# Eight-head graph attention on one core: the output projection moved from the third to the second step of each pair on TensorE

## The chip, the cores and the metric

The kernel runs on one core of a Trainium2 chip. The metric is the device time of one execution in microseconds (us). Every timed number is the median of some runs; a profiled execution is one more run, read by the hardware profiler, with a time of its own.

## The reference

A stack of four graph layers over x (16 batches, 512 nodes, 64 channels) and one 512 x 512 matrix `adj`. After each layer comes `x = layernorm(x + layer(x))`. The change lies in the second layer, graph attention with eight heads of 128 channels. Its core:

```python
def gat_layer(x, graph, W, b):
    h = x @ W
    s = jnp.einsum('bnd,bmd->bnm', h, h) * graph
    s = jnp.where(s == 0.0, NEG_INF, s)
    a = jax.nn.softmax(s, axis=2)
    return jnp.einsum('bnm,bmd->bnd', a, h) + b
heads = jax.vmap(lambda W, b: gat_layer(flow_x, graph, W, b))(Wh, bh)
cat = jnp.moveaxis(heads, 0, 2).reshape(B, N, H * D)
x = jax.nn.leaky_relu(cat, negative_slope=0.01)
out = gat_layer(x, graph, W_out, b_out)
```

The 1024 concatenated channels go through a leaky ReLU and meet `W_out` (1024 x 64). That product, `x @ W_out`, is what the change moves; the kernel adds it up over the heads.

## The kernel before

**Stages.** Layer 0 (three message-passing steps), the eight heads, the outer attention layer, a graph convolution, a last attention layer, and the output. Each engine runs its own instruction list in order, and semaphores (`h_...`) tie the lists together. The loop of the heads is the function `heads_pe` on TensorE and `heads_dve`, `heads_act` and `heads_pool` on the others; it takes well over half of the time.

**Pairs and steps.** Two heads of one batch are a pair; there are 64 pairs (`PAIRS`), four for each batch. The loop counts steps g, with `i, t = divmod(g, 4)`: i is the pair whose scores are made, and t = 0..3 is a tile of 128 of its 512 rows. The loop is a software pipeline: later stages of earlier pairs stand in the same step.

**What TensorE does in a step**, in the order of its list (h = 0, 1 are the two heads, each with its bank):

- Scores of pair i, tile t: three pairs of products, L954, L956 and L958, in row halves of the array (head 0 in rows 0 to 63, head 1 in rows 64 to 127), into banks 0 and 1. They first wait on `h_mx`, the count of row maxima that VectorE has taken from these two banks (L1320). L958 raises `h_S`, which releases that reduction.
- At t=3, the head products of pair i-2 (L967) into banks 6 and 7. They wait on `h_pxn`, `h_al` and `h_rrow`.
- Transposes (L753) of the probabilities of step g-2, four for each head, into banks 2 and 3.
- At t=1, the features of the next pair (L935, L936) into bank 7, and the transpose of the reciprocals (L753 out of `h_rc`).
- The weighted sum (L1014), in column halves of the array, into bank 4: row block 0 at t=3, blocks 1 and 2 at t=0, block 3 at t=1, where `h_av` is raised. At t=2 it has no part.
- The output projection of pair i-3 (L1024), also in column halves, into bank 5: `wo_all` times `zz` (the trace calls this tile `hf`, whose memory it shares). It waits on `h_lr`, the leaky ReLU of VectorE, and every fourth pair on `h_gev`, the copy of bank 5 by ScalarE.
- Once in four pairs, at t=0: the transposes of the next batch (`sides`), and in another pair the turned result of a batch (L1002).

**What VectorE does in a step**: two reductions (L1320) of the new scores; at t=2 the scaling of the weighted sum (L1328, raises `h_pxn`; the trace calls the tile `z`) and the low half of the next pair's features (L1306, `features_low`, raises `h_al`); at t=0 the two leaky ReLUs (L1332, raise `h_lr`); then two L1343 that make the argument of the exponential, and at t=0 a reciprocal (L1350). A product of fp32 operands is two MATMUL instructions in the trace.

Of the kernel before, what the change touches and what calls it, by code (L numbers as in the profile page):

```python
# [24 lines left out]
PAIRS = B * HEADS // 2  # L25
# [17 lines left out]
def gnn_stack_program(nc, x, adj, iv, W1, b1, W2, b2, Wh, bh, Wo, bo, W_l2, W_l3, a_l3, bias_l3, out):  # L43
    with ExitStack() as ctx:
# [706 lines left out]
        def _(pe):  # L751
# [170 lines left out]
            def heads_pe():  # L922
# [20 lines left out]
                for g in range(HSTEPS + HTAIL):  # L943
                    i, t = divmod(g, T)
# [62 lines left out]
                    if 0 <= ia < PAIRS and parts:  # L1007
# [7 lines left out]
                                               pT_all[:, ia % 2, h, m, :], start=(m == 0), stop=(m == T - 1))  # L1015
                        if t == 1:
                            mm.then_inc(h_av, 1)
                    if t == 2 and 0 <= i - 3 < PAIRS:
                        ig = i - 3
                        pe.wait_ge(h_lr, 2 * ig + 2)  # L1020
                        if ig % 4 == 0 and ig >= 4:
                            pe.wait_ge(h_gev, ig // 4)
                        for h in range(2):
                            mm = pe.matmul(banks[5][h * D:(h + 1) * D, :], wo_all[:, ig % 4 * 2 + h, :], zz[:, h, :],  # L1024
                                           start=(ig % 4 == 0), stop=(ig % 4 == 3))
                        mm.then_inc(h_G, 1)

            heads_pe()
            attention(outer)

# [378 lines left out]
```

## Time and profile before

| | |
|---|---|
| median of three timed runs | 1623.73 us (1617.56 to 1633.45) |
| the profiled execution, its own time | 1592.92 us |
| its span | 1591.1 us |
| granted TensorE clock over the span | 0.933 of full speed |
| TensorE busy with products | 1459.0 us, 92% |
| VectorE busy | 1215.7 us, 76% |
| ScalarE busy | 1086.5 us, 68% |
| GpSimd busy | 473.9 us, 30% |

The span is that of the profiled execution, and 1.8 us of its time lie outside it. The busy shares are means over all stages; a change in one stage is judged by what ends last there. In a timeline, a row's time covers a run of instructions merged into one, and a bracket says how long the engine stood idle before it and who released it.

### The profile page before, as it was taken

To read this page: it belongs to the slowest core of one execution; us is meant where nothing else is said; L and a number is where in the kernel's file an instruction comes from. 1 tells how busy PE (TensorE), PEld (TensorE's weight loads), DVE (VectorE), ACT (ScalarE), POOL (GpSimd) and SP (SyncE) were. 2 spreads that over 40 slices of the span, in tenths; PEclk is the share of its full clock that TensorE was granted. 3 is DMA by queue.
4 is the path that set the end of the run, shared out by engine and by line. 5 is a ranking of instruction groups with operands and counts; after the bars stand their busy time and mean duration, and the time that the engine had idled before them with its cause. 6 is when DMAs were issued, how large, how long until landed. Compare 5 with 4: busy or idle time off the path is not lost.

```text
span 1591.1 us, 28218 instructions
## 1 busy us (share of the span) xinstructions
PE 1459.0 (92%) x8316; PEld 891.1 (56%) x8316; DVE 1215.7 (76%) x2906; ACT 1086.5 (68%) x2449; POOL 473.9 (30%) x1066
## 2 busy tenths in 40 slices
PE   6998589999999999999999999999899977599992
PEld 5666345555555554555555555555367756478882
DVE  3335688888888888888888888888478889666667
ACT  3212288888888888878887887888567753576772
POOL 1010233333333333333333333333155523300100
PEclk9999799999999999999999999999889988776876
DMA  7000000000000000000000000000000000000002
GB/s 145 14 1 0 0 14 21 15 21 22 19 17 21 21 15 21 22 17 19 22 21 15 21 21 21 15 21 21 14 1 1 1 1 1 1 1 1 0 1 53
DMA packets 41994, 27.11 MB, mean 17 GB/s; under 512 B 31616, under 2 KB 33152, under 8 KB 41856
## 3 DMA queue, kind: packets, MB, share of 16 engines
q1 hardware_dynamic: 39872, 24.79, 6.1%
q8 instruction: 65, 1.06, 0.3%
q10 hardware_dynamic: 1984, 0.66, 0.2%
q14 instruction: 73, 0.60, 0.1%
HBM read 23.08 MB, written 2.36 MB: 16 GB/s over the span
## 4 chain that ended last, share of the span: by engine, by line
PE 74%; DVE 8%; ACT 2%; issue 2%; POOL 0%; DVEq 0%; POOLq 0%; ACTq 0%
PE bank L753 22%; PE bank L1014 16%; PE bank L888 7%; PE bank L954 7%; PE bank L1024 4%; PE bank L967 4%; PE bank L958 4%; PE bank L956 4%; PE bank L859 2%; PE bank L867 1%; PE bank L869 1%; DVE sc L1320 1%; PE bank L858 1%; DVE X L1107 1%; PE bank L1002 1%
## 5 line engine op out<-in xcount | busy, mean ns | idle before, releaser
L705 ACT ACTIVATE pr<-ex,ng 128x512 f32<-128x512 f32 x512 | 366.2, 719 | 163.9 <-POOL ng L468 107.2
L1320 DVE CUSTOM_DVE_ANT_0 sc<-bank,A 128x512 f32<-128x512 f32 x512 | 332.8, 688 | 126.6 <-PE bank L958 126.3
L753 PE MATMUL bank<-ident,pr 128*128 128x128 f32 x2560 | 375.6, 287 | 1.8 <-ACT pT_all L679 0.8
L753 PEld LDWEIGHTS bank<-ident,pr 128*128 128x128 f32 x2560 | 285.0, 145 | 154.7 <-issue 133.3
L1343 DVE SCALAR_TENSOR_TENSOR ex<-sc 128x512 f32<-128x512 f32 x512 | 331.9, 690 | 0.0
L463 POOL TENSOR_SCALAR pb<-mx 128x2 f32<-128x2 f32 x256 | 124.8, 487 | 577.2 <-DVE mx L1320 575.5
L679 ACT COPY pT_all<-bank 128x512 f32<-128x512 f32 x512 | 271.1, 581 | 4.6 <-PE bank L753 3.1
L1014 PE MATMUL bank<-pT_all,xd 128*64 128x512 f32 x1024 | 261.6, 611 | 0.0
L954 PEld LDWEIGHTS bank<-x_st_all,hr 64*128 64x128 f32 x512 | 48.1, 184 | 211.2 <-issue 153.6
L888 PE MATMUL bank<-hb,pT_all 128*128 128x64 f32 x1024 | 144.5, 292 | 0.0
L888 PEld LDWEIGHTS bank<-hb,pT_all 128*128 128x128 f32 x1024 | 142.0, 215 | 0.0
L954 PE MATMUL bank<-x_st_all,hr 64*128 64x512 f32 x512 | 128.7, 499 | 7.0 <-DVE mx L1320 5.5
L464 POOL TENSOR_SCALAR pn<-mx 128x2 f32<-128x2 f32 x256 | 129.9, 507 | 0.0
L403 POOL TENSOR_SCALAR ng<-mx 128x1 f32<-128x1 f32 x128 | 53.5, 418 | 224.5 <-DVE mx L1231 203.2
L607 ACT COPY pT_all<-bank 128x512 f32<-128x512 f32 x128 | 74.9, 585 | 44.1 <-PE bank L753 43.9
L958 PE MATMUL bank<-x_st_all,hr 64*128 64x512 f32 x512 | 102.2, 395 | 0.0
L956 PE MATMUL bank<-x_st_all,hl 64*128 64x512 f32 x512 | 102.0, 395 | 0.0
L1014 PEld LDWEIGHTS bank<-pT_all,xd 128*64 128x64 f32 x1024 | 56.5, 135 | 76.5 <-issue 73.3
L705 ACT ACTIVATION_READ_ACCUMULATOR pr<-ex,ng 128x1 f32 x512 | 98.1, 192 | 0.0
L694 ACT ACTIVATE hf<-bank,bh_col 128x512 f32<-128x512 f32 x128 | 81.5, 694 | 6.6 <-PE bank L967 6.6
L1332 DVE SCALAR_TENSOR_TENSOR hf<-hf 128x512 f32<-128x512 f32 x128 | 82.4, 686 | 4.5 <-ACT hf L694 4.5
L468 POOL TENSOR_TENSOR ng<-pb,pn 128x2 f32<-128x2 f32 x256 | 75.7, 296 | 21.3
(167 smaller groups left out, 2124.0 us busy)
## 6 DMA issues: line engine op xcount, KB each, us to landing
hb<-rc_rows SPq DMA_DIRECT2D x128, 128.0 KB, 2.9
G<-in_x_dram SPq DMA_DIRECT2D x4, 512.0 KB, 9.4
X<-in_x_dram SPq DMA_DIRECT2D x4, 512.0 KB, 6.7
out_dram<-X SPq DMA_DIRECT2D x16, 128.0 KB, 2.2
A<-in_adj_dram SPq DMA_DIRECT2D x4, 256.0 KB, 4.6
rc_rows<-rrow SPq DMA_DIRECT2D x64, 4.0 KB
v_st_all<-in_L_gnn_Wh_dram ACTq DMA_DIRECT2D x4, 128.0 KB, 5.9
wo_all<-in_L_gnn_W_out_dram SPq DMA_DIRECT2D x1, 256.0 KB, 2.8
```

The source lines that it names most:

```text
L463: pool.tensor_scalar(pb[:, f, :], mx2[:, f, :], 0.0, GROW, ALU.is_equal, ALU.mult).then_inc(h_pb, 1)
L464: pool.tensor_scalar(pn[:, f, :], mx2[:, f, :], -GROW, None, ALU.mult).then_inc(h_pb, 1)
L679: act.copy(pT_all[:, iq % 2, h, :, tq * P:(tq + 1) * P], banks[2 + h][:, :].rearrange("p (m c) -> p m c", m=T)).then_inc(h_pt, 1)
L705: act.activation(pr[:, 2 * f + h, :], ex[:, 2 * f + h, :], ACT.Exp, bias=ng2[:, f, h:h + 1], scale=-GROW, accum_out=h_ls[:, i % 2, h, t:t ...
L753: return pe.transpose(to, of, ident[0:parts, 0:parts])
L888: mm = pe.matmul(banks[6 + slot][:, part * D:(part + 1) * D], pT[:, slot, m, part * P:(part + 1) * P], hb[:, slot, m, 0:D], start=(m == 0) ...
L954: pe.matmul(banks[h][:, :], hr[side[h], par, tile], xh[bp][side[h], :], start=True, stop=False)
L956: pe.matmul(banks[h][:, :], hl[side[h], par, tile], xh[bp][side[h], :], start=False, stop=False)
L958: pe.matmul(banks[h][:, :], hr[side[h], par, tile], xl[bp][side[h], :], start=False, stop=True)\
L1014: mm = pe.matmul(banks[4][h * D:(h + 1) * D, :], xd[:, ia // 4 % 2, m, 0, :], pT_all[:, ia % 2, h, m, :], start=(m == 0), stop=(m == T - 1))
L1320: dve.tensor_tensor_reduce(sc[:, 2 * f + h, :], banks[h][:, :], A[:, t, :], 1.0, LOWEST, ALU.mult, ALU.max, mx2[:, f, h:h + 1]).then_inc(h ...
L1343: dve.scalar_tensor_tensor(out=ex[:, 2 * f + h, :], in0=sc[:, 2 * f + h, :], scalar=0.0, in1=sc[:, 2 * f + h, :], op0=ALU.is_equal, op1=AL ...
```

## The change

The condition on L1018 says `t == 1` in place of `t == 2`. The two projection products of pair i-3 stand in TensorE's list directly behind row block 3 of the weighted sum, and no longer behind the transposes of the next step. The waits on `h_lr` and `h_gev` and the raise of `h_G` move with them. The number of instructions is the same, and the lists of all other engines are the same.

```diff
@@ -1015,7 +1015,7 @@
                                                pT_all[:, ia % 2, h, m, :], start=(m == 0), stop=(m == T - 1))
                         if t == 1:
                             mm.then_inc(h_av, 1)
-                    if t == 2 and 0 <= i - 3 < PAIRS:
+                    if t == 1 and 0 <= i - 3 < PAIRS:
                         ig = i - 3
                         pe.wait_ge(h_lr, 2 * ig + 2)
                         if ig % 4 == 0 and ig >= 4:
```

TensorE's list before the change, in an ordinary pair, from the transpose of the reciprocals at t=1 to the head products at t=3. A name before the arrow is the bank written, the names behind it are the operands, and the bracket holds the semaphores waited on.

```order
L753 MATMUL bank<-ident,h_rc 8x128 [waits h_z,h_rcp]
L1014 MATMUL bank<-pT_all,xd 64x512 x2
L954 MATMUL bank<-x_st_all,hr 128x512 [waits h_mx]
...
L753 MATMUL bank<-ident,pr 128x128 x3
L1024 MATMUL bank<-hf,wo_all 64x512 [waits h_lr]
L1024 MATMUL bank<-hf,wo_all 64x512
L954 MATMUL bank<-x_st_all,hr 128x512 [waits h_mx]
...
L958 MATMUL bank<-x_st_all,hr 128x512 x2
L967 MATMUL bank<-z,v_st_all 128x512 [waits h_rrow,h_al,h_pxn]
```

Here the projection stands between the transposes of t=2 and the scores of t=3.

The same stretch of TensorE's list with the change:

```order
L753 MATMUL bank<-ident,h_rc 8x128 [waits h_z,h_rcp]
L1014 MATMUL bank<-pT_all,xd 64x512 x2
L1024 MATMUL bank<-hf,wo_all 64x512 [waits h_lr]
L1024 MATMUL bank<-hf,wo_all 64x512
L954 MATMUL bank<-x_st_all,hr 128x512 [waits h_mx]
...
L753 MATMUL bank<-ident,pr 128x128 x3
L954 MATMUL bank<-x_st_all,hr 128x512 [waits h_mx]
...
L958 MATMUL bank<-x_st_all,hr 128x512 x2
L967 MATMUL bank<-z,v_st_all 128x512 [waits h_rrow,h_al,h_pxn]
```

The projection now stands ahead of the scores of t=2, and only transposes are left between the scores of t=2 and those of t=3.

VectorE's list at t=2, which is the same before and with the change:

```order
L1320 ISA sc,mx<-bank0,A 128x512 [waits h_S,h_ng]
L1320 ISA mx 128x1
L1320 ISA sc,mx<-bank1,A 128x512 [waits h_S]
L1320 ISA mx 128x1
L1328 TENSOR_TENSOR z<-bank4,hb 128x512 [waits h_Z,h_rcbc,h_av]
L1306 TENSOR_TENSOR hl<-bank7,hr 128x512 [waits h_ah]
```

Nothing moved here: the reductions, the scaling and the low half of the features stand behind the scores of t=2 (`h_S`) in one row.

## Rows read from the trace of the kernel before

**Rows 1.** The page: TensorE's busy time, and busy tenths and granted clock in 40 slices.

```profile
PE 1459.0 (92%) x8316; PEld 891.1 (56%) x8316; DVE 1215.7 (76%) x2906; ACT 1086.5 (68%) x2449; POOL 473.9 (30%) x1066
...
PE   6998589999999999999999999999899977599992
...
PEclk9999799999999999999999999999889988776876
```

**Rows 2.** Windows: stretch, its length, busy us (instructions) by engine, granted clock, DMA.

```profile
200.00:205.00 5.00, 4.51 (x21) 2.71 (x17) 2.76 (x7) 4.99 (x12) 1.42 (x6) 0.50 0.00 0
...
210.00:227.00 17.00, 14.66 (x94) 8.52 (x94) 14.25 (x36) 14.75 (x37) 7.10 (x18) 1.00 0.05 18
227.00:233.00 6.00, 5.23 (x33) 2.69 (x30) 4.74 (x10) 4.22 (x11) 0.61 (x3) 1.00 0.09 26
241.79:1118.39 876.60, 866.65 (x5156) 447.71 (x5154) 756.85 (x1755) 716.43 (x1724) 308.91 (x734) 1.00 0.06 19
```

**Rows 3.** Chain of work that ended last, one pair: start us, us, what.

```profile
601.88 1.87 PE bank L1014 x8
...
606.24 1.01 PE bank L1014 x4
...
608.14 1.03 PE bank L753 x8
609.17 1.01 PE bank L1024 x4
```

**Rows 4.** Timeline of TensorE, an ordinary pair (i=3), t=2 to t=3.

```profile
241.79 0.50 PE L954 MATMUL bank<-x_st_all,hr 64*128 64x512 f32 x2
...
242.68 1.09 PE L753 MATMUL bank<-ident,pr 128*128 128x128 f32 x8
243.71 1.08 PE L1024 MATMUL bank<-hf,wo_all 128*64 128x512 f32 x4
244.72 0.50 PE L954 MATMUL bank<-x_st_all,hr 64*128 64x512 f32 x2
...
245.51 1.12 PE L967 MATMUL bank<-z,v_st_all 64*128 64x512 f32 x4
```

**Rows 5.** Timeline of VectorE in the same stretch.

```profile
242.90 0.69 DVE L1320 CUSTOM_DVE_ANT_0 sc<-bank,A 128x512 f32<-128x512 f32 x1 [0.99 <-PE bank L958]
...
244.13 0.69 DVE L1328 TENSOR_TENSOR z<-bank,hb 128x512 f32<-128x512 f32 x1
244.73 0.68 DVE L1306 TENSOR_TENSOR hl<-bank,hr 128x512 fp32r<-128x512 f32 x1
245.33 0.68 DVE L1343 SCALAR_TENSOR_TENSOR ex<-sc 128x512 f32<-128x512 f32 x1
```

**Rows 6.** Timeline of TensorE, pair i=2, in which L1024 doesn't stand yet.

```profile
227.69 0.50 PE L954 MATMUL bank<-x_st_all,hr 64*128 64x512 f32 x2
...
228.59 1.09 PE L753 MATMUL bank<-ident,pr 128*128 128x128 f32 x8
230.17 0.50 PE L954 MATMUL bank<-x_st_all,hr 64*128 64x512 f32 x2 [0.49 <-DVE mx L1320]
...
231.41 1.13 PE L967 MATMUL bank<-z,v_st_all 64*128 64x512 f32 x4 [0.28 <-issue]
```

**Rows 7.** Timeline of VectorE in pair i=2.

```profile
228.80 0.69 DVE L1320 CUSTOM_DVE_ANT_0 sc<-bank,A 128x512 f32<-128x512 f32 x1 [1.26 <-PE bank L958]
...
230.03 0.69 DVE L1328 TENSOR_TENSOR z<-bank,hb 128x512 f32<-128x512 f32 x1
230.63 0.68 DVE L1306 TENSOR_TENSOR hl<-bank,hr 128x512 fp32r<-128x512 f32 x1
231.23 1.28 DVE L1343 SCALAR_TENSOR_TENSOR ex<-sc 128x512 f32<-128x512 f32 x2
```

**Rows 8.** Timeline around the new place of L1024: leaky ReLU, weighted sum, next scores.

```profile
602.23 1.29 DVE L1332 SCALAR_TENSOR_TENSOR hf<-hf 128x512 f32<-128x512 f32 x2
...
606.17 1.08 PE L1014 MATMUL bank<-pT_all,xd 128*64 128x512 f32 x4
...
607.18 0.50 PE L954 MATMUL bank<-x_st_all,hr 64*128 64x512 f32 x2
```

**Rows 9.** Timeline of VectorE in the last pair with scores (i=63), t=2.

```profile
1120.73 0.69 DVE L1328 TENSOR_TENSOR z<-bank,hb 128x512 f32<-128x512 f32 x1
1121.33 1.28 DVE L1343 SCALAR_TENSOR_TENSOR ex<-sc 128x512 f32<-128x512 f32 x2
```

## The prediction

> **What bounds the kernel now.** First the page: TensorE is busy 92% of the span, and its row of tenths is full all through the middle, where the heads run [rows 1]. Then the windows: from the scores of t=2 in pair i=3 to those in pair i=63, 876.6 us, TensorE is busy 866.65 us at a granted clock of 1.00, VectorE 756.85 us [rows 2]. These are 60 pair periods of 876.6 / 60 = 14.61 us each. So the heads are bound by TensorE's list on the whole, and the first thought is that only the cost of TensorE's instructions counts. The chain of waits agrees: it is a string of TensorE rows, and it holds both L1014 and L1024 [rows 3].
>
> But VectorE is used to 86% there, and its work is not spread evenly over the four steps. So the timelines of TensorE and of VectorE are laid side by side for the step that loses the projection. The reader should take one distance from them: from the start of the scores of t=2 to the start of the head products L967 at t=3. In an ordinary pair TensorE has no gap in it, and it takes 245.51 - 241.79 = 3.72 us [rows 4]. VectorE has a chain of its own over the same stretch: its first reduction starts 1.11 us after the scores (242.90), two reductions take 1.23 us (to 244.13), the scaling L1328 0.60, the low half of the features L1306 0.60 (to 245.33), and the products that wait for it start 0.18 us behind that, at 245.51 [rows 5]. The sum is 1.11 + 1.23 + 0.60 + 0.60 + 0.18 = 3.72 us. The two engines arrive together. TensorE waits for nothing, but it has nothing to give away there either.
>
> **The change part by part.**
>
> What is added at t=1. The projection is two fp32 products in column halves, four instructions in the trace. Alone behind transposes such a group costs 1.01 us on the chain, whether it is L1014 x4 or L1024 x4. Twice the group in a row (L1014 x8 at t=0) costs 1.87 us, so the second one costs 1.87 - 1.01 = 0.86 us [rows 3]. The moved L1024 stands directly behind L1014 and has the same shape, so I take 0.86 us; 1.01 us is the upper bound, should the change of operand start a new group. All of it is on the path: what stands behind it in TensorE's list is the scores of t=2, and VectorE waits for just these (0.99 us idle before its reduction) [rows 5]. Everything on the other engines that follows from these scores shifts by 0.86 us.
>
> What is removed at t=2. On paper TensorE saves 1.01 us between the scores of t=2 and those of t=3. The kernel before has a pair in which this step is already as the change makes it: i=2, where L1024 doesn't stand yet, since pair -1 has no projection, while the scaling, the features and L967 are all there. In it the scores of t=3 start 230.17 - 227.69 = 2.48 us after those of t=2, held for 0.49 us by the row maxima, and not 1.91 us, which is what TensorE's work alone would leave of 244.72 - 241.79 = 2.93 us less 1.01. Then L967 starts at 231.41, again after a gap, 231.41 - 227.69 = 3.72 us behind the scores of t=2 [rows 6]. This is the same 3.72 us as with L1024 in it [rows 4]. VectorE's rows say why: 1.11 us to the first reduction, 1.23, 0.60, 0.60, and 0.18 to L967, the same chain with the same numbers, and no idle time within it, so no DMA holds the scaling there [rows 7]. The saving is 3.72 - 3.72 = 0.00 us. Its bounds are 0 and 1.01 us; I take 0, since the row is not a near one but the very arrangement.
>
> New waits of the moved products. `h_lr`: both leaky ReLUs of the pair end at 603.52, and L1024 would start at about 607.2, 3.7 us later [rows 8]. The copy of bank 5 by ScalarE (`h_gev`) is already waited for by L1002 in the step before, at t=0 of the same pair, and costs nothing new. ScalarE's wait on `h_G` at t=3 gets easier, since the raise comes a step earlier.
>
> From L967 on, the list is as before: transposes, L1014, the steps t=0 and t=1. VectorE and ScalarE enter this stretch at the same distance from L967 as before, so its length stays, and with the added 0.86 us the ordinary period would go from 14.1 to 14.96 us.
>
> The sum. The projection stands beside scores in pairs i = 3 to 63. In the first 60 of them (up to i=62) the features of the next pair exist: 60 x 0.86 = 51.6 us. In i=63 there is no L1306: its t=2 scores start at 1118.39 [rows 2], and the scaling is done by 1121.33 [rows 9], 2.94 us behind them. So only the wait for the maxima is left, 2.48 us [rows 6], and L967 starts 0.79 us behind the t=3 scores [rows 4]: 3.27 us in place of 3.72, a gain of 0.45 against the 0.86, 0.4 us net. Behind it no scores follow, the steps are led by latencies, and L1024 stands behind L1014 there in both lists: 0. In all 52.0 us.
>
> Against the profiled execution's own time: 1592.9 + 52.0 = 1644.9 us, with a span of about 1643. The median of the timed runs is 1623.7, 30.8 us above that execution, and the rows don't show where; the term is a count of waits in a stretch that stays the same, so it is added as it is: 1623.7 + 52.0 = 1675.7, say 1676 us (3.2% slower).
>
> One rule against the trace. The change opens short gaps on TensorE in every pair. From 210 to 227 us the loop was starting up with 17.00 - 14.66 = 2.34 us of gaps, 14% of the stretch, and the granted clock was 1.00; in the stretch with pair i=2's two gaps it was 1.00 too [rows 2]. With the change the gaps are 0.49 + 0.28 us in 15 us, 5%. So my sum has no term for the clock. The Trainium skill, "TensorE: Matmul & The Clock Gate", section "A second HAM failure mode: psum-queue depth-cycling", reports a kernel whose frequent micro-idles between groups of products made the clock swing between its two levels. By that rule the time would be that of the clock rival below; these rows disagree with it for gaps of this size.
>
> **The rivals.**
>
> Partly hidden. The gap ahead of L967 in pair i=2 is marked as issue, not as a wait for VectorE. If it belonged to that early pair alone and only the wait for the row maxima stayed, the stretch would be 2.48 + 0.79 = 3.27 us, the gain 0.45, the net cost 0.41 us a pair: 60 x 0.41 = 25 us, 1649 us. Against it: L967 follows VectorE's L1306 by the same 0.18 us in both pairs [rows 5, 7]. 0.08.
>
> Faster: one entry into column halves fewer. If VectorE's chain at t=2 gave way to TensorE's, each period would be TensorE's own work, and the change would save 1.01 - 0.86 = 0.15 us a pair: -9 us, 1615 us. It turns from a loss to a gain where VectorE's chain from the t=2 scores to L967 falls under 3.72 - 0.86 = 2.86 us, and is worth the whole 0.15 at 3.72 - 1.01 = 2.71. It is 3.72 in every pair that I read, and its start hangs on these same scores, so it can't move ahead of them. 0.05. With a chain in between, the time would be about as before: 0.03.
>
> The clock falls. If the gaps cost the clock, TensorE would run a share of the pairs at 1.2 GHz, the level of 0.50 [rows 2], and such a pair of some 14 us would take up to twice that. A tenth of the pairs would be 6 x 14 = 84 us on top, 1760 us. 0.04.
>
> The moved wait bites, so that the projection holds back the scores of t=2. It would take a leaky ReLU 3.7 us later than now [rows 8], and nothing in the change delays it. It would only add to the forecast, and shares the 0.04 above.
>
> **How the numbers follow.** The forecast, 1676 us, has 0.80. Its own range comes from the bounds: the added group at 1.01 us in place of 0.86 would be 60 x 0.15 = 9 us more, and the timed runs before lie from 6 below to 10 above their median. That makes 1667 to 1690. The next likeliest case is the partly hidden one, and with it the range is 1649 to 1690, which leaves out 0.12. A measurement of this kernel can tell about 1% from no change. Slower by over 1% (above 1640) are the forecast, the partly hidden case and the clock: 0.92; within 1%: 0.03; faster by over 1%, where the faster rival's -0.6% would have to come out larger, hardly more than its chance: I give 0.02 and count the rest of it, 0.03, as within 1%, which makes 0.06.
>
> **What would show each step.** In the changed kernel's chain L1014 and L1024 of t=1 should take 1.87 us together. In the timeline of t=2 the scores of t=3 should start 2.48 us after those of t=2 with a wait for L1320 of about 0.5 us, and L967 3.72 us after them, 0.18 us behind VectorE's last row. The windows should show TensorE's busy time in the heads about 9 us lower or so and its idle time some 60 x 0.75 us higher, with the clock at 1.00. Ordinary periods should be 14.96 us apart. The prediction is wrong if L967 comes clearly less than 3.72 us behind the t=2 scores, if these start later than 0.86 us after their old place, or if the stretch from L967 to the next t=2 scores changes by anything but that.

## The result, and the profile after

The changed kernel takes 1649.22 us (median of 4 runs, 1645.74 to 1652.90) against 1620.64 us of the kernel before (4 runs, 1597.80 to 1633.45): a ratio of 1.0259, 95% interval 1.0142 to 1.0376. A second measurement with more runs gave 1643.55 us (6 runs) against 1594.56 (17 runs), a ratio of 1.0336, 1.0296 to 1.0376. The ratios are not quotients of these medians, since they leave out the slow runs, those over 1.5% above the fastest of their kernel, which had a lower granted clock. The kernel has become slower by about 3%; the first measurement alone, whose interval starts at 1.4%, leaves the size open, and the second settles it. The profiled execution after took 1651.76 us, with a span of 1650.0.

The windows come first, the stretch from the t=2 scores of pair i=3 to those of pair i=63, in the kernel after (stretch, its length, TensorE busy, granted clock, DMA):

```profile
243.17:1171.20 928.03, 872.23 (x5158) 1.00 0.06 18
```

Before it was 876.60 us [rows 2]. These 60 pairs are 51.43 us longer, 0.857 us each, at the same clock of 1.00. The whole profiled span is 58.9 us longer, so 7.5 us lie outside the stretch, where each run differs (below).

Where a pair spends it is seen in TensorE's timeline of pair i=3, from the new place of the projection to the next transposes. It answers to [rows 4]:

```profile
241.30 1.08 PE L1014 MATMUL bank<-pT_all,xd 128*64 128x512 f32 x4
242.21 1.03 PE L1024 MATMUL bank<-hf,wo_all 128*64 128x512 f32 x4
243.17 0.50 PE L954 MATMUL bank<-x_st_all,hr 64*128 64x512 f32 x2
...
244.06 1.09 PE L753 MATMUL bank<-ident,pr 128*128 128x128 f32 x8
245.64 0.50 PE L954 MATMUL bank<-x_st_all,hr 64*128 64x512 f32 x2 [0.48 <-DVE mx L1320]
...
246.88 1.13 PE L967 MATMUL bank<-z,v_st_all 64*128 64x512 f32 x4 [0.28 <-issue]
247.94 1.09 PE L753 MATMUL bank<-ident,pr 128*128 128x128 f32 x8
```

The weighted sum and the projection take 243.17 - 241.30 = 1.87 us together, where the weighted sum alone took 1.01 [rows 3]. Then the t=3 scores come 2.47 us behind those of t=2 instead of 2.93, with a wait for the maxima, and the head products come 246.88 - 243.17 = 3.71 us behind them, the same as before. The saving at t=2 has turned into two waits. VectorE's timeline of the same place, which answers to [rows 5]:

```profile
244.27 0.69 DVE L1320 CUSTOM_DVE_ANT_0 sc<-bank,A 128x512 f32<-128x512 f32 x1 [1.84 <-PE bank L958]
...
245.50 0.69 DVE L1328 TENSOR_TENSOR z<-bank,hb 128x512 f32<-128x512 f32 x1
246.10 0.68 DVE L1306 TENSOR_TENSOR hl<-bank,hr 128x512 fp32r<-128x512 f32 x1
246.70 1.28 DVE L1343 SCALAR_TENSOR_TENSOR ex<-sc 128x512 f32<-128x512 f32 x2
```

VectorE stood idle 1.84 us before the t=2 maxima and not 0.99, an increase of 0.85, since the scores come so much later. From there its chain runs without a gap to 246.70, and the head products follow 0.18 us behind. Over the whole kernel the groups of the profile after say the same (busy us, mean ns, then idle time before and who ended it):

```profile
L954 PE MATMUL bank<-x_st_all,hr 64*128 64x512 f32 x512 | 128.9, 500 | 36.3 <-DVE mx L1320 34.8 <-DVE hl L1306 1.5
...
L967 PE MATMUL bank<-z,v_st_all 64*128 64x512 f32 x256 | 72.1, 633 | 17.0 <-issue 17.0
...
L967 PEld LDWEIGHTS bank<-z,v_st_all 64*128 64x128 f32 x256 | 21.1, 184 | 43.6 <-DVE z L1328 43.6
```

For the products the gap ahead of L967 is called issue; the row of its weight load names VectorE. It names L1328, though L1306, for which L967 waits too, ends later; that L1306 counts is shown by the run with the shorter chain below. In the kernel before, these three groups had idle times of 7.0, 0.3 and 16.7 us.

### The profile page after: what moved, and what is told of

It reads as the page before. It is cut to its first block, busy times and chain, and to the rows that moved or that the text cites. A ratio compares the mean times of both kernels' runs of the same rounds, so it can differ in the third digit from the quotient of the medians.

```text
span 1650.0 us, 28218 instructions
## 1 busy us (share of the span) xinstructions
PE 1470.3 (89%) x8316; PEld 902.0 (55%) x8316; DVE 1218.1 (74%) x2906; ACT 1086.5 (66%) x2449; POOL 475.7 (29%) x1066
## 3 DMA queue, kind: packets, MB, share of 16 engines
q8 instruction: 65, 1.06, 0.3%
## 4 chain that ended last, share of the span: by engine, by line
issue 41%; PE 27%; POOL 20%; DVE 9%; ACT 2%; ACTq 1%; POOLq 0%; DVEq 0%
POOL pb L463 8%; POOL pn L464 7%; PE bank L888 7%; PE bank L753 6%; POOL ng L468 5%; PE bank L859 2%; PE bank L787 1%; PE bank L788 1%; PE bank L789 1%; DVE X L1107 1%; PE bank L811 1%; PE bank L810 1%; DVE X L1126 1%; DVE mean L1105 1%; PE bank L869 1%
## 5 line engine op out<-in xcount | busy, mean ns | idle before, releaser
L1014 PE MATMUL bank<-pT_all,xd 128*64 128x512 f32 x1024 | 261.6, 611 | 0.0
L888 PE MATMUL bank<-hb,pT_all 128*128 128x64 f32 x1024 | 148.3, 297 | 0.4 <-ACT pT_all L607 0.4
L888 PEld LDWEIGHTS bank<-hb,pT_all 128*128 128x128 f32 x1024 | 145.8, 220 | 0.6 <-ACT pT_all L607 0.6
L1014 PEld LDWEIGHTS bank<-pT_all,xd 128*64 128x64 f32 x1024 | 56.5, 135 | 76.6 <-issue 73.4
L967 PE MATMUL bank<-z,v_st_all 64*128 64x512 f32 x256 | 72.1, 633 | 17.0 <-issue 17.0
```

The source lines that it names most:

```text
L888: mm = pe.matmul(banks[6 + slot][:, part * D:(part + 1) * D], pT[:, slot, m, part * P:(part + 1) * P], hb[:, slot, m, 0:D], start=(m == 0) ...
L1014: mm = pe.matmul(banks[4][h * D:(h + 1) * D, :], xd[:, ia // 4 % 2, m, 0, :], pT_all[:, ia % 2, h, m, :], start=(m == 0), stop=(m == T - 1))
```

## The experiments

In each kernel the yardstick is the same stretch of 60 pairs; its clock was 1.00 in all of them.

**The changed kernel again.** No edit.

> The changed kernel once more, to measure the ratio and to see how far the stages beside the heads vary from run to run. From the first t=2 scores with a projection pair (i=3) to those of pair i=63, the trace of the changed kernel had 928.0 us against 876.6 before, 0.857 us a pair. My theory (VectorE's chain from the scores to the head products holds TensorE at t=2, so all of the moved group is added) expects 928 us again within 1 us in that stretch, whatever the whole time is. The rival, that the loss depends on the run, expects a stretch that differs by several us. Ratio expected: 1.032, in 1.02 to 1.04.

```profile
241.72:1169.83 928.11, 872.11 (x5158) 1.00 0.06 18
```

928.11 us, within 0.1 of the first trace. The ratio measured with it is 0.0336 x 1594.56 = 53.6 us, where the forecast had 52.0. The loss in the heads doesn't depend on the run.

**Less projection at t=2, in the kernel before.**

```diff
+w = D if ig % 4 in (1, 2) else N
-mm = pe.matmul(banks[5][h * D:(h + 1) * D, :], wo_all[:, ig % 4 * 2 + h, :], zz[:, h, :],
+mm = pe.matmul(banks[5][h * D:(h + 1) * D, 0:w], wo_all[:, ig % 4 * 2 + h, :], zz[:, h, 0:w],
```

This kernel leaves out 448 of the 512 columns of the projection in two pairs of four, so its output is not that of the reference; it only serves to take the time of a shorter group.

> The kernel before with the projection at t=2, but for the second and third pair of each batch only the first 64 of the 512 columns are projected; the other 448 columns of those two pairs are left out of the sum. Theory (VectorE's chain ends no earlier than TensorE's work at t=2): taking most of the projection away there gives nothing. Head products stay 3.72 us behind the t=2 scores, and the stretch of 60 pairs stays at 876.6 us within 1. Rival (TensorE's list alone bounds the heads): the group shrinks from 1.01 us to some 0.3, and 30 pairs of 60 save 0.7 us each, 21 us, so that the stretch is about 856 us.

The window of the stretch, and the timeline of a pair with the narrow group (L1025 is the projection there):

```profile
241.58:1118.14 876.56, 851.52 (x5157) 1.00 0.06 19
```

```profile
255.68 0.50 PE L954 MATMUL bank<-x_st_all,hr 64*128 64x512 f32 x2
...
257.59 0.34 PE L1025 MATMUL bank<-hf,wo_all 128*64 128x64 f32 x4
258.15 0.50 PE L954 MATMUL bank<-x_st_all,hr 64*128 64x512 f32 x2 [0.22 <-DVE mx L1321]
...
259.39 1.13 PE L967 MATMUL bank<-z,v_st_all 64*128 64x512 f32 x4 [0.28 <-issue]
```

TensorE is busy 866.65 - 851.52 = 15.1 us less, and the stretch is as long as before, to 0.04 us. The head products stand 3.71 us behind the t=2 scores. At t=2 the projection was free: work taken away there saves nothing. The one execution took 1602.66 us.

**An extra projection at t=2, in the changed kernel.** In one pair of four the two products stand at both places.

```diff
+if t == 1 and 0 <= i - 3 < PAIRS and (i - 3) % 4 == 0:
+    ...
+    for h in range(2):
+        pe.matmul(banks[5][h * D:(h + 1) * D, :], wo_all[:, 2 * 0 + h, :], zz[:, h, :],
+                  start=True, stop=True)
-if t == 1 and 0 <= i - 3 < PAIRS:
+if t == (2 if (i - 3) % 4 == 0 else 1) and 0 <= i - 3 < PAIRS:
```

> The changed kernel, but every fourth pair (the first of each batch) does its projection twice: once at t=1, and the same two products once more at t=2 behind the transposes, where the kernel before has them; the second result overwrites the first, so the output is the same. Theory: at t=2 TensorE waits 0.49 us for the maxima and 0.28 us for the features, so a whole extra group of 1.01 us there costs nothing: in the pairs that have it the t=3 scores come 2.93 us and the head products 3.72 us behind the t=2 scores, and the stretch of 60 pairs stays at 928.0 us within 1. Rival (work in TensorE's list always costs): 15 groups of 1.01 us, 943 us.

The windows, of the first stage after the heads and of the 60 pairs:

```profile
1202.00:1300.00 98.00, 96.90 (x373) 0.55 0.00 1
...
241.81:1169.71 927.90, 883.57 (x5217) 1.00 0.06 18
```

TensorE does 883.57 - 872.23 = 11.3 us more, in a stretch of 927.90 us, no longer than 928.03. In a pair with the extra group the t=3 scores come 2.92 us and the head products 3.72 us behind the t=2 scores. Work put in at t=2 costs nothing either. The whole time of this one run, 1677.45 us, says nothing on the edit: the second row's stretch is unchanged, and the first row shows what is longer, a granted clock of 0.55 in the stage after the heads.

**VectorE's chain made shorter, in the changed kernel.** ScalarE copies the next pair's features ahead of its exponentials of t=1, and VectorE makes their low half at the end of t=1, no longer at t=2.

```diff
 (ScalarE)
+if t == 1 and i + 1 < PAIRS:
+    features_high(i + 1)
 if g < HSTEPS:
     ...
-if t == 1 and i + 1 < PAIRS:
-    features_high(i + 1)
 (VectorE)
-if t == 2 and i + 1 < PAIRS:
-    features_low(i + 1)
 if g < HSTEPS:
     ...
+if t == 1 and i + 1 < PAIRS:
+    features_low(i + 1)
```

> The changed kernel, with the next pair's features copied by ScalarE ahead of its exponentials of t=1 and their low half made by VectorE at the end of t=1, in its idle time, and no longer at t=2. Theory: VectorE's chain at t=2 is 0.60 us shorter, so only the wait for the row maxima is left (2.48 us) and the head products stand 0.79 us behind the t=3 scores: 3.27 us in place of 3.72, 0.45 us a pair, the stretch of 60 pairs 928 - 27 = 901 us. Rival (the gap ahead of the head products comes from elsewhere, such as the change between column halves, full array and row halves): 3.72 stays and the stretch stays at 928. A second rival: the earlier copy disturbs ScalarE or VectorE at t=1 and gives the 0.45 back there.

The window and TensorE's timeline of pair i=3:

```profile
244.32:1139.04 894.72, 855.56 (x5156) 1.00 0.06 19
```

```profile
244.32 0.50 PE L954 MATMUL bank<-x_st_all,hr 64*128 64x512 f32 x2
...
246.80 0.50 PE L954 MATMUL bank<-x_st_all,hr 64*128 64x512 f32 x2 [0.49 <-DVE mx L1320]
...
247.61 1.02 PE L967 MATMUL bank<-z,v_st_all 64*128 64x512 f32 x4
248.56 1.09 PE L753 MATMUL bank<-ident,pr 128*128 128x128 f32 x8
```

The second wait is gone and the first one stays: the head products come 247.61 - 244.32 = 3.29 us behind the scores. So it was VectorE's chain that held them: the order of TensorE's list, with its changes between halves and the full array, is the same in both kernels. The stretch is 33.3 us shorter, of which some 26 are this wait (0.42 us in this pair, 0.44 on average over all). The other 7 us I had not expected: L967 takes 0.95 us to the next transposes here and 1.06 in the changed kernel, 60 x 0.11 us. The time of the kernel against the kernel before was 1.0141 (1.0092 to 1.0190), from 1.0336 without the edit.

**The same edit in the kernel before.**

> The same edit on the kernel before. Theory: at t=2 TensorE's own work and VectorE's chain end together at 3.72 us; with VectorE's shortened by 0.60, TensorE's work still takes 3.72. No change: the stretch of 60 pairs stays at 876.6 within 2 us and the time is the same within noise. Rival (VectorE alone is the bound there): the stretch falls by up to 0.4 us a pair, 24 us.

```profile
243.85:1114.07 870.22, 860.25 (x5156) 1.00 0.06 20
```

```profile
243.85 0.50 PE L954 MATMUL bank<-x_st_all,hr 64*128 64x512 f32 x2
...
247.57 1.02 PE L967 MATMUL bank<-z,v_st_all 64*128 64x512 f32 x4
248.52 1.09 PE L753 MATMUL bank<-ident,pr 128*128 128x128 f32 x8
```

The head products still come 3.72 us behind the scores, now by TensorE's own work alone: the two chains did tie. But the stretch is 6.4 us shorter, where I had allowed 2. Here too L967 takes 0.95 and not 1.06 us: 60 x 0.11 us. TensorE's weight loads (PEld) show why. The first row is from the kernel before, the second from this run, both in pair i=3:

```profile
245.48 0.33 PEld L967 LDWEIGHTS bank<-z,v_st_all 64*128 64x128 f32 x4 [0.24 <-issue]
...
247.34 0.42 PEld L967 LDWEIGHTS bank<-z,v_st_all 64*128 64x128 f32 x4
```

Before, the load starts 0.03 us ahead of its products (245.51), behind an idle time of 0.24 us; here it starts 0.23 us ahead of them (247.57), while the scores still run. The kernel before has one pair of the second kind itself: in i=63, without L1306, the load starts at 1121.89, the products at 1122.12, and these take 0.96 us to the next transposes. So this tenth goes with VectorE's L1306 as well, and not with the new order on ScalarE.

In whole time it is 0.9981 (0.9955 to 1.0007), no difference that was measured. Between this kernel and the one with the moved projection the stretches differ by 894.72 - 870.22 = 24.5 us, 0.41 us a pair, the price of the rival "partly hidden": with VectorE's chain shorter, half of the moved group comes back.

**The kernel before, with the early features, and the transpose of the reciprocals behind the weighted sum.** The block of `transpose(banks[6][0:2 * T, 0:P], h_rc...)` with its waits moves from ahead of the weighted sum to the end of the step.

> The kernel before with the early features of the other two runs, and the transpose of the reciprocals moved behind the weighted sum of t=1. Once in four pairs that transpose waits 0.71 us for VectorE's x_st_all row (L1301) with the weighted sum queued behind it; behind the sum (1.01 us) the wait should be covered. Expected: the stretch of 60 pairs from 870.2 to about 860 us (15 x 0.7 us less), unless the place between column halves and row halves costs the transpose 0.1 us a pair, which gives 6 us back: 860 to 866. Against the kernel before's 876.6 that is a ratio of about 0.99. Rival: the wait only moves on to the t=2 scores, 870.

```profile
242.09:1105.68 863.59, 863.59 (x5156) 1.00 0.06 20
```

863.59 us, and TensorE is busy in all of it. The pair with the wait fell from 15.32 to 14.53 us between head products, and an ordinary one rose from 14.00 to 14.09, the 0.1 us that the transpose costs in its new place. (The pair with the wait is the one in which the next batch comes in, and the wait is one of 0.71 us for L1301.) Time: 0.9955 (0.9927 to 0.9984).

**With row block 3 of the weighted sum at t=0.**

```diff
-parts = {3: (0,), 0: (1, 2), 1: (3,), 2: ()}[t]
+parts = {3: (0,), 0: (1, 2, 3), 1: (), 2: ()}[t]
 ...
-if t == 1:
+if t == 0:
     mm.then_inc(h_av, 1)
```

> As the run above, with row block 3 of the weighted sum at t=0 behind blocks 1 and 2 in place of t=1. One entry into column halves fewer: 1.01 - 0.86 = 0.15 us a pair, 9 us. But t=1 then has only 2.5 us of TensorE's work against 2.48 for the maxima, and VectorE has its reductions, the two L1343 and the features there (1.11 + 1.23 + 1.22 + 0.60 = 4.16 us from the t=1 scores), so the t=2 maxima come late. I expect no gain or a small loss against the run above, by the same cause as in the changed kernel: work taken out of a step in which VectorE's chain is as long. If only TensorE's list counted: 9 us less.

```profile
243.05:1108.72 865.67, 854.78 (x5155) 1.00 0.06 20
```

```profile
285.94 0.27 PE L753 MATMUL bank<-ident,h_rc 128*8 128x128 f32 x1 [0.71 <-DVE x_st_all L1301]
```

TensorE has 8.8 us less to do, the entry into column halves, and the stretch is 2.1 us longer than without the edit. The cause I had expected, late maxima, is only a small part of it. The ordinary pair did get shorter, from 14.09 to 13.93 us: 0.15 for the entry, 0.1 for the transpose, which stands behind the features again, less 0.08 by which VectorE's maxima hold the t=3 scores (they start 1.09 us behind the projection, and 1.01 without the edit). What makes the stretch longer is the pair with the next batch, from 14.54 to 15.15 us: the transpose of the reciprocals has no weighted sum ahead of it any more, so the wait of the second row is open again, 14 times 0.71 us. The one execution took 1594.67 us.

**With row block 0 at t=0 instead.**

```diff
-ia = (g - 7) // T
-parts = {3: (0,), 0: (1, 2), 1: (3,), 2: ()}[t]
+ia = (g - 8) // T
+parts = {3: (), 0: (0, 1, 2), 1: (3,), 2: ()}[t]
 ...
-if t == 3:
+if t == 0:
     pe.wait_ge(h_pt, 8 * ia + 8)
```

> As the run before last, with row block 0 of the weighted sum at t=0 in place of t=3, so that blocks 0, 1 and 2 stand together and t=3 has none. One entry fewer, 0.15 us a pair, 9 us. At t=3 TensorE then has scores 0.8, head products 0.95 and transposes 1.02 = 2.8 us, and the maxima must be there by then; with the features gone from t=2 VectorE's reductions of t=3 start about 0.6 us earlier than before. I expect a gain of 4 to 9 us against that run. If the maxima come late, t=0 scores wait and it is lost.

```profile
242.36:1113.39 871.03, 861.34 (x5155) 1.00 0.06 20
```

```profile
293.17 1.08 PE L992 MATMUL bank<-fold,gT 128*128 128x64 f32 x8 [0.61 <-ACT hf L694]
```

871.03 us, 7.4 more, where I had expected 4 to 9 less. The ordinary pair did fall to 13.94 us, but the pair with the turned result (L992 here, L1002 before) took 15.64 in place of 14.92, by the wait in the row above. The one execution took 1588.47 us.

**The same with the turned result behind the row blocks.** The block that holds L1002 moves behind the weighted sum of t=0.

> As the run with row block 0 at t=0, with the turned result of a batch (L1002 of the kernel before) behind the three row blocks of t=0 in place of ahead of them. Without the move the ordinary period fell from 14.09 to 13.94 us, as one entry into column halves fewer should give, but the one pair in four with the turned result took 15.64 in place of 14.92, since it waited 0.61 us for ScalarE's output that this product needs free, with the weighted sum queued behind it. Behind the sum that wait should be covered: 15 x 0.6 = 9 to 11 us less than 871.0, so 860 to 862 us for the stretch of 60 pairs, 2 to 4 us below the 863.6 of the early-features kernel with the transpose moved, and a ratio of about 0.990 to the kernel before. Rival: the turned result then comes late for ScalarE's copy and for the next transposes into the same bank, and the wait appears at t=1.

```profile
244.75:1105.79 861.04, 860.54 (x5156) 1.00 0.06 20
```

861.04 us, as expected, 15.6 below the kernel before, and 1580.68 us (7 runs) against 1597.29 (12 runs): 0.9898 (0.9859 to 0.9936). This kernel beats both, by 1% against the kernel before. It also saves an entry into column halves, but out of a step (t=3) in which no wait for VectorE appears. Of the 15.6 us that saving is the smallest part, 2.5 (863.59 to 861.04): the ordinary pairs gain 0.15 us each, the other two of four are 0.09 and 0.06 us longer.

## Why the prediction was right, and where it was off

**What bounds t=2: right, and shown.** VectorE's chain ties with TensorE's list from the t=2 scores to L967. Taking work away there (876.56 us), adding work (927.90) and shortening VectorE's chain (894.72) each did what the tie asks.

**The added group, 0.86 us: right.** L1014 and L1024 take 1.87 us together, and the pairs are 0.857 us longer on average.

**The saving, 0.00 us: right,** as pair i=2 had shown it: 2.47 and 3.71 us against 2.48 and 3.72. Pair i=63 came out at 3.27, as worked out.

**"TensorE waits for nothing" there: wrong by 0.1 us a pair.** It did wait in the kernel before, by so little that no gap was marked. L967 took 1.06 us to the next transposes, and 0.95 with the features early, 6.4 us in all. It changed nothing in the sum, as the wait was there on both sides.

**The sum, 52.0 us: right in size.** For the stretch of 60 pairs it had 51.6 us, and 51.43 were measured; by the better measured ratio the whole is 53.6 us.

**The base of 1623.7 us: the step that failed,** and why 1676 was 27 us too high. I added the sum to the median of three runs, as if the 30.8 us between it and the profiled execution belonged to the kernel. They belong to the runs. The later stages take a different granted clock from run to run. The first stage after the heads shows it, here in the profile before and in that of the kernel before with the early features:

```profile
1150.00:1250.00 100.00, 98.31 (x598) 0.93 0.00 1
```

```profile
1145.00:1245.00 100.00, 97.75 (x486) 0.75 0.00 1
```

In the same 100 us and at the same busy time TensorE gets through 598 instructions at 0.93, 486 at 0.75 and, in the run with the extra projection, 373 in 98 us at 0.55. The execution with 0.75 took 1610.11 us, 17.2 us more than that of the kernel before, though its stretch of 60 pairs is 6.4 us shorter: from the end of the stretch to the end of the span it takes 494.2 us, and the kernel before 472.7.

The 17 runs of the kernel before in the second measurement lie in two groups, 13 from 1587.4 to 1597.0 us and 4 from 1617.2 to 1622.0, and the three that I had (1617.6 to 1633.5) lie in the upper group or above it. In a third measurement the upper ones of 17 runs spread from 1610.1 to 1645.3. On the profiled time the forecast was 1644.9, and the medians after are 1643.55 and 1649.22. No upper run of the kernel before itself was profiled, so that its 30.8 us lie in just these stages is inferred from the other kernels' traces, and why the clock is granted so differently there wasn't tried.

**The range: held by luck.** The measured 1649.22 us lies 0.2 us above the lower end of the stated range, 1649 to 1690, and that end had been put there for the rival "partly hidden", which the traces refute. The forecast's own range, 1667 to 1690, missed it, and the 1643.55 us of the second measurement lie below both. What came true by its mechanism is the difference and its causes, not the absolute time.

**What was said of the traces.** Periods of 14.96 us, the wait of 0.5 us for the maxima and the clock of 1.00 came as said. Idle time rose by 55.80 - 9.95 = 45.9 us, 60 x 0.76, as said; but TensorE's busy time rose by 5.6 us, where I had said that it would fall by 9. The likely reason, not shown by a run, is that the end of a group counts as busy where a gap follows and is covered by the next group otherwise; idle and busy together make up the 51.4. And the chain of waits doesn't show the pair of groups: after the change it follows GpSimd and issue through the heads, so the timeline had to serve.

**The rivals.** Partly hidden: refuted for this kernel, and its price was found (0.41 us a pair) once VectorE's chain was cut. Faster: refuted; but its 0.15 us for an entry is real, as the ordinary pair of 13.94 us in place of 14.09 shows once row block 0 stands with blocks 1 and 2. The clock: refuted, the granted clock was 1.00 over the stretch of the heads, with gaps of 6%. The Trainium skill, "TensorE: Matmul & The Clock Gate", section "A second HAM failure mode: psum-queue depth-cycling", reports that frequent micro-idles between groups of products made the clock swing between its two levels; this trace disagrees with that for its gaps of 0.3 and 0.5 us in every pair.

## What to carry to other kernels

In a loop of unequal steps the engine that is busy 99% of the time isn't the bound of every step: look, for each step that an edit shortens, for the distance from its first product to the next wait, and for another engine's chain over the same distance. Start-up iterations of a software pipeline are free experiments: one of them may run without just the work that is to be moved. And add a difference to a time only after asking which runs the time came from.

## What the runs showed of the hardware

- A wait that ends just before its products still costs, with no gap marked ahead of them. In the kernel before, VectorE's last row ended just ahead of L967, its weight load started 0.03 us before the products, and these took 1.06 us to the next group. Where that row had long been done, the load started 0.23 us before them, and they took 0.95 us. The row of the weight load shows such a wait: 16.7 us of idle time before, 43.6 after the change, and 7.0 with the features early.
- Groups in column halves behind each other: one alone cost 1.01 us, two 1.87, three 2.73 (`x12` with row block 0 at t=0), and two of different operands (the sum and the projection) 1.87 too. Saving one entry gave 0.15 us in the ordinary pairs (14.09 to 13.94 us), and nothing in the other two of four.
